# Two weight loads change their DMA queue in a four-layer graph network

## The chip, the cores and the metric

The kernel runs on all 8 cores of one Trainium2 chip. Each core works on 4 of the 32 graphs and loads its own copy of the weights; the cores do not talk to each other. The metric is the device time of the slowest core in microseconds (us). The profile is of one execution; its page is of the slowest core, core 7, and the other cores can be asked for singly.

## The reference, cut to what matters

Each graph has 256 nodes with 128 features (x) and a 256x256 adjacency (adj). Four layers follow each other, each with a LayerNorm and a ReLU ahead and a residual behind. The change touches loads that the first two layers use.

```python
h = relu(layernorm(x))                       # layer 0
norm = (sum(adj, -1) + 1e-6) ** -0.5
f_hom = adj @ ((h @ theta) * norm) * norm
f_het = h @ W_h
gate = sigmoid(h @ W_t + b_t)
x = x + elu(gate * f_hom + (1 - gate) * f_het)
h = layernorm(relu(layernorm(x))) * gamma + beta   # layer 1
L = eye - s_out * adj * s_in
x = x + softplus(h @ W_self + (L @ h) @ W_neigh)
...                                          # layer 2: neighbour sum and an MLP with RMSNorm
...                                          # layer 3: graph attention with 8 heads
```

## The kernel before, in words

A core holds four graphs, numbered 0 to 3. The work of each engine is a list written out by hand: every step is a small function (with its waits on semaphores in it), and the lists at the end of each engine's part call the steps of the four graphs in an interleaved order. An engine does its list strictly in order; a step that waits holds everything behind it on that engine.

Loads are issued from two engines. SyncE (SP) issues through `load` (L265): for each graph first `x_in` (128 KB, semaphore `x_loaded`), then the adjacency `A` (256 KB, semaphore `adj_in`), for graphs 0 to 3; then seven short vectors into `short_rows` (gamma, beta, q_w, k_w, b1, rms_w, fc_b; semaphore `i_short`), then `w_neigh` (`i_l1`), `w1`, `rmsw_rows`, `fc_w`, `fp_w`, `fp_b`, `w2`, `b2` and three scalars. Behind these SP writes rows of ones and of keys for layer 3 and stores the results. ScalarE (ACT) issues at the head of its list: theta (L507), b_t (L517), w_h (L510), w_t (L513) and w_self (L520); then it loads its table for logarithm and exponential (L523) and starts to compute. theta, w_h and w_t are 64 KB each, side by side in one tile `w_proj`; with b_t they count on one semaphore `i_proj`. w_self is 64 KB and counts on `i_l1` with w_neigh.

The first steps on TensorE (PE), in order: 18 passes of warm-up matmuls (`keep_warm`, L1593; a float32 product is two passes), `adj_transpose(0)` (L1644, waits for A of graph 0), `transpose0(0)` (L1581), `project(0, 0)`, `adj_transpose(1)`, `project(0, 1)`, `adj_transpose(2)`, `transpose0(1)`, `prep_short` (L1598) and `hop0(0)`. `project` (L1655 to L1664) multiplies the rows by theta, w_h and w_t at once:

```python
if r == 0:
    pe.wait_ge(i_proj, LOADED * 4)
    pe.wait_ge(columns_ready[p], C_0)
...
mm(layer_banks[p][r][:, 0:3 * D], ht[p][:, r * P:(r + 1) * P], w_proj[:, :], stop=False)
```

`prep_short` turns the seven short vectors into columns and waits for all seven (`i_short`, 7 loads). `hop0` is the product of layer 0 with the adjacency; it waits for `y`, which ScalarE writes in `project_scaled` (L667), and that needs the roots of the degrees, which VectorE (DVE) prepares in `degrees` (L1091, L1092) behind `stats0(1)` (L1067, which waits for x of graph 1). Products, transposes and evacuations of float32 tiles share lines: L1577 is the helper of all matmuls, so `project(0, 0)` is the row with `ps_s<-w_proj,ht`, `hop0(0)` the row with `ps_s<-y,AT`.

On VectorE `prep_l1` (L981) adds w_self and w_neigh and waits for both loads; behind it in the list stand the gate product of graph 0 and the rest of layer 0. No other step reads w_self.

Of the kernel before, what the change touches and what calls it, by code (L numbers as in the profile page):

```python
# [14 lines left out]
def four_layer_gnn_kernel(nc, x, adj, theta, w_h, w_t, b_t, gamma, beta, w_self, w_neigh, epsilon,  # L15
# [8 lines left out]
    B, N, D = x.shape  # L24
# [15 lines left out]
    LOADED = 16  # L40

    adj_v = adj.rearrange("b n m -> (b n) m").rearrange("(t r p) m -> t p r m", r=R, p=P)
    x_v = x.rearrange("b n d -> (b n) d").rearrange("(t r p) d -> t p r d", r=R, p=P)
# [12 lines left out]
    with ctx:  # L56
        def sb(name, shape, dt=fp32):
            return ctx.enter_context(nc.sbuf_tensor(name, shape, dt))

        def graph_sb(name, shape, dt=fp32):  # L60
            return [sb(f"{name}{p}", shape, dt) for p in range(GRAPHS)]

        def sem(name):
            return ctx.enter_context(nc.semaphore(name))

        def graph_sem(name):
            return [sem(f"{name}{p}") for p in range(GRAPHS)]
# [11 lines left out]
        w_proj = sb("w_proj", [P, 3 * D])  # L79
        bt_pad = sb("bt_pad", [P, D])  # L80
        w_l1 = sb("w_l1", [P, 2 * D])
        w_self_sb = sb("w_self_sb", [P, D])
# [38 lines left out]
        A = graph_sb("A", [P, R, N])  # L121
        AT = graph_sb("AT", [P, HALVES, N])
        x_in = graph_sb("x_in", [P, R, D])
# [66 lines left out]
        i_proj = sem("i_proj")  # L190
        i_l1 = sem("i_l1")
# [23 lines left out]
        adj_in = graph_sem("adj_in")  # L215
        x_loaded = graph_sem("x_loaded")
# [45 lines left out]
        @block.sync  # L262
        def _(sp):
            def load(dst, src, semaphore):
                sp.dma_start(dst, src).then_inc(semaphore, LOADED)  # L265

            def row(vector):
                return vector.rearrange("(a n) -> a n", a=1)

            def load_graph(p):  # L270
                load(x_in[p][:, :, :], x_v[p], x_loaded[p])
                load(A[p][:, :, :], adj_v[p], adj_in[p])

            load_graph(0)
            load_graph(1)
            load_graph(2)
            load_graph(3)
            for k, vector in enumerate((gamma, beta)):
                load(short_rows[k:k + 1, :], row(vector), i_short)
            for k, vector in enumerate((q_w, k_w)):  # L280
                load(short_rows[2 + k:3 + k, :], vector.rearrange("d a -> a d"), i_short)
            load(short_rows[4:4 + HB, :], b1.rearrange("(b p) -> b p", p=P), i_short)
            load(short_rows[4 + HB:4 + 2 * HB, :], rms_w.rearrange("(b p) -> b p", p=P), i_short)
            load(short_rows[4 + 2 * HB:4 + 2 * HB + HEADS, :], fc_b.rearrange("(h e) -> h e", e=P), i_short)
            load(w_l1[:, D:2 * D], w_neigh, i_l1)
            load(w1_sb[:, :], w1, i_w1)
            load(rmsw_rows[:, :], row(rms_w).to_broadcast([P, HID]), i_w1)
            load(fc_sb, fc_w, i_heads)
            load(fp_sb[:, :, 0:D], fp_w.rearrange("(h e) d -> e h d", e=P), i_heads)
            load(fpb_rows[:, :], row(fp_b).to_broadcast([P, D]), i_heads)  # L290
            load(w2_sb[:, :, :], w2.rearrange("(b p) d -> p b d", p=P), i_mlp)
            load(b2_rows[:, :], row(b2).to_broadcast([P, D]), i_mlp)
            load(eps_col[:, :], epsilon.to_broadcast([P, 1]), i_scalars)
            load(qkb_sb[:, 0:1], row(q_b), i_scalars)
            load(qkb_sb[:, 1:2], row(k_b), i_scalars)

            def mark_rows(i):

                sp.wait_ge(p_pick, 1)
                sp.wait_ge(p_rows, i + 1)  # L300
                for h in range(HEADS):
                    load(key_rows[i][h:h + 2 * GROUP + 1:GROUP, h, :], ones_bf[:, :], keys_ready[i])

            def keys(p):

                sp.wait_ge(p_rows, p % 2 + 1)
                sp.wait_ge(columns_ready[p], C_QK)
                if p >= 2:

                    sp.wait_ge(scored, 2 * UNITS * (p - 1))  # L310
                for part in range(3):
                    if part > 0:
                        sp.wait_ge(qk_split[p], part + 1)
                    load(key_rows[p % 2][ROWS + part:ROWS + part + 1, :, :],
                         qk_cols[p][GROUP * part + HEADS:GROUP * part + 2 * HEADS, :], keys_ready[p])

            def store(p):
                sp.wait_ge(result_ready, p + 1)
                load(out_v[p], x_in[p][:, :, :], stored)

            for i in range(2):
                mark_rows(i)
            for p in range(GRAPHS):
                keys(p)
            for p in range(GRAPHS):
                store(p)
            sp.wait_ge(stored, LOADED * GRAPHS)
# [177 lines left out]
        def _(act):  # L505
            def load_theta():
                act.dma_start(w_proj[:, 0:D], theta).then_inc(i_proj, LOADED)  # L507

            def load_w_h():
                act.dma_start(w_proj[:, D:2 * D], w_h).then_inc(i_proj, LOADED)  # L510

            def load_w_t():
                act.dma_start(w_proj[:, 2 * D:3 * D], w_t).then_inc(i_proj, LOADED)  # L513

            def load_b_t():
                act.wait_ge(p_const, 1)
                act.dma_start(bt_pad[0:1, :], b_t.rearrange("(a n) -> a n", a=1)).then_inc(i_proj, LOADED)  # L517

            def load_w_self():
                act.dma_start(w_self_sb[:, :], w_self).then_inc(i_l1, LOADED)  # L520

            def table_log_exp():
                act.preload_act_table_set("natural_log_exp_and_others")  # L523
# [173 lines left out]

            load_theta()
            load_b_t()
            load_w_h()  # L700
            load_w_t()
            load_w_self()
            table_log_exp()
            log_var(0, 0)
            rstd(0, 0)
# [1366 lines left out]
```

## Time and profile before

| | us |
|---|---|
| median of 3 runs (lowest, highest) | 137.64 (136.99, 137.9) |
| the profiled execution, its own time | 136.57 |
| its span on the slowest core (core 7) | 134.7 |
| spans of the other seven cores | 133.2 to 133.9 |
| PE busy on core 7 | 124.9 (93%) |
| DVE, ACT, POOL busy on core 7 | 113.8, 112.5, 82.7 |
| data moved by DMA on core 7 | 4.66 MB |

The span runs from the first to the last instruction of a core. The time of an execution holds the span and what lies around it. A timeline row gives the start, the duration, the engine, the line, the operation and its tiles; in brackets stands how long the engine was idle before, and what ended the idle time. "SPq" and "ACTq" are DMA issues; the time of such a row is the issue alone, not the transfer.

### The profile page before, as it was taken

The numbers are of one execution on the slowest core, as the hardware profiler recorded it, in microseconds if no ns is written. First come the engines' busy times: TensorE is split into PE (matmuls) and PEld (weight loads), VectorE is DVE, ScalarE is ACT, GpSimd is POOL, SyncE is SP. The second block draws the span as 40 slices with busy tenths as digits, with TensorE's granted clock in tenths as the row PEclk, the third lists the DMA queues.
The fourth block names the chain that finished last, engine by engine and source line by source line (L and its number), as shares of the span: only waits on it lengthen the run. The fifth ranks groups of instructions, "written<-read, shape, count | busy, mean of one in ns | idle before, by whom it ended". The sixth has DMA issues, their size and how long they took to land.

```text
span 134.7 us, 3056 instructions; the slowest of 8 cores (133.2 to 134.7 us)
## 1 busy us (share of the span) xinstructions
PE 124.9 (93%) x895; PEld 110.6 (82%) x895; DVE 113.8 (84%) x496; ACT 112.5 (83%) x342; POOL 82.7 (61%) x125
## 2 busy tenths in 40 slices
PE   4976999999899999998999999999999999999990
PEld 4864888789789979776888897898889898999980
DVE  0648799999998799989999998979999989769841
ACT  0469699985699986799998999999999998997821
POOL 8924181338538029990585289989999988980000
PEclk9999999999999999999999999999999999999997
DMA  3787970000000000000000000000000000000023
GB/s 111 172 250 133 285 206 2 7 2 0 0 5 2 0 0 1 5 7 0 0 4 2 5 0 0 1 2 6 0 4 1 7 0 0 0 0 5 0 62 94
DMA packets 6765, 4.66 MB, mean 35 GB/s; under 512 B 697, under 2 KB 6366, under 8 KB 6750
## 3 DMA queue, kind: packets, MB, share of 16 engines
q1 hardware_dynamic: 6172, 4.22, 11.5%
q10 hardware_dynamic: 578, 0.26, 1.0%
q8 instruction: 7, 0.11, 0.4%
q14 instruction: 8, 0.07, 0.2%
HBM read 3.88 MB, written 0.52 MB: 33 GB/s over the span
## 4 chain that ended last, share of the span: by engine, by line
PE 61%; DVE 13%; POOL 6%; ACT 6%; SPq 5%; issue 4%; DMA 3%; POOLq 0%; DVEq 0%
PE ps_o L1812 21%; PE ps_x L1577 16%; PE ps_s L1577 8%; PE ps_t L1796 7%; SPq L265 5%; PE ps_x L1796 4%; POOL xn L390 3%; DMA short_rows<-L_gnn_fc_b_dram 3%; PE ps_t L1577 3%; DVE st L1067 2%; PE ps_o L1577 2%; PE ps_x L1581 1%; DVE mix L1121 1%; ACT L626 1%; ACT y L587 1%
## 5 line engine op out<-in xcount | busy, mean ns | idle before, releaser
L430 POOL TENSOR_SCALAR S<-S,rc 128x256 f32<-128x256 f32 x56 | 35.1, 644 | 9.1 <-DVE rc L1301 9.0
L1812 PE MATMUL ps_o<-G,ET 128*128 128x128 f32 x256 | 33.6, 276 | 0.0
L1812 PEld LDWEIGHTS ps_o<-G,ET 128*128 128x128 f32 x256 | 31.7, 192 | 0.9 <-issue 0.2
L680 ACT ACTIVATE S<-S,nm 128x256 f32<-128x256 f32 x64 | 31.9, 502 | 0.3 <-DVE S L1295 0.2
L1282 DVE CUSTOM_DVE_ANT_0 S<-ps_s,A 128x256 f32<-128x256 f32 x64 | 24.2, 418 | 1.7 <-issue 1.4
L1295 DVE SCALAR_TENSOR_TENSOR S<-S 128x1024 f32<-128x1024 f32 x16 | 19.4, 1214 | 0.0
L1577 PE MATMUL ps_o<-ident 128*128 128x128 f32 x62 | 11.6, 320 | 1.8 <-POOL ident L337 1.8
L691 ACT ACTIVATE ET<-ps_t 128x512 f32<-128x512 f32 x20 | 11.8, 589 | 1.7 <-PE ps_t L1796 0.9
L680 ACT ACTIVATION_READ_ACCUMULATOR S<-S,nm 128x1 f32 x64 | 12.3, 192 | 0.0
L1577 PE MATMUL ps_s<-key_rows,qk_cols 128*128 128x512 bf16 x32 | 12.1, 383 | 0.1
L1577 PEld LDWEIGHTS ps_o<-ident 128*128 128x128 f32 x62 | 10.4, 232 | 2.1 <-POOL ident L337 1.8
L1796 PE MATMUL ps_t<-ident,S 128*128 128x128 f32 x80 | 12.1, 273 | 0.0
L1796 PEld LDWEIGHTS ps_t<-ident,S 128*128 128x128 f32 x80 | 9.5, 141 | 0.7 <-POOL S L430 0.2
L390 POOL TENSOR_SCALAR xn<-x_in,mv,rs 128x128 f32<-128x128 f32 x4 | 3.5, 882 | 7.2 <-ACT rs L552 7.2
L523 ACT ACT_TABLE_LOAD x4 | 5.1, 1283 | 3.2 <-issue 3.2
L1796 PE MATMUL ps_x<-ident,S 128*128 128x128 f32 x48 | 7.2, 273 | 0.0
L646 ACT ACTIVATE G<-ps_x 128x512 f32<-128x512 f32 x12 | 7.0, 586 | 0.0
L1577 PE MATMUL ps_x<-y,AT 128*128 128x128 f32 x48 | 6.7, 282 | 0.1
L1577 PEld LDWEIGHTS ps_x<-w_sb,G 128*128 128x128 f32 x48 | 5.6, 192 | 1.2 <-issue 1.2
L1577 PE MATMUL ps_x<-w_sb,G 128*128 128x128 f32 x48 | 6.1, 280 | 0.3 <-ACT G L631 0.2
L1577 PE MATMUL ps_x<-w_high,zt_high 128*128 128x512 f32 x12 | 6.1, 508 | 0.0
L1577 PEld LDWEIGHTS ps_x<-y,AT 128*128 128x128 f32 x48 | 5.8, 191 | 0.3 <-ACT y L667 0.2
(253 smaller groups left out, 343.8 us busy)
## 6 DMA issues: line engine op xcount, KB each, us to landing
A<-adj_dram SPq DMA_DIRECT2D x4, 256.0 KB, 6.6
x_in<-x_dram SPq DMA_DIRECT2D x4, 128.0 KB, 6.5
w_sb<-L_gnn_W_dram SPq DMA_DIRECT2D x2, 256.0 KB, 5.8
G<-L_gnn_fc_w_dram SPq DMA_DIRECT2D x1, 512.0 KB, 6.4
G<-L_gnn_fp_w_dram SPq DMA_DIRECT2D x1, 512.0 KB, 7.5
out_dram<-x_in SPq DMA_DIRECT2D x4, 128.0 KB, 1.9
rmsw_rows<-L_gnn_rms_weight_dram SPq DMA_DIRECT2D x1, 256.0 KB, 5.6
key_rows<-ones_bf SPq DMA_DIRECT2D x16, 1.5 KB
```

What stands on the lines that cost most here:

```text
L265: sp.dma_start(dst, src).then_inc(semaphore, LOADED)
L390: last = pool.tensor_scalar(xn[p][:, r, :], src[:, r, :], mv[p][:, r, 0:1], rs[p][:, r:r + 1], ALU.subtract, ALU.mult)
L430: last = pool.tensor_scalar(weights, weights, rc[n % RING][:, k:k + 1], 1.0, ALU.mult, ALU.mult)
L523: act.preload_act_table_set("natural_log_exp_and_others")
L646: act.activation(G[p][:, k // 2, 4 * (k % 2):4 * (k % 2) + 4, :].rearrange("p h d -> p (h d)"), feature_banks[p][k % 2][:, :], ACT.Copy).t ...
L680: ins = act.activation(scores_, scores_, ACT.Exp, bias=nm[n % RING][:, k:k + 1], scale=-1.0, accum_out=sm[n % RING][:, k:k + 1])
L691: act.activation(ET[j][:, :, :].rearrange("p a n -> p (a n)"), turn_banks[p][j][:, :], ACT.Copy)\
L1282: last = dve.tensor_tensor_reduce(S[n % RING][:, j, i, :], ps_s[i][:, j * N:(j + 1) * N], A[p][:, i, :], 1.0, 3e38, ALU.add, ALU.min, mx[n ...
L1295: dve.scalar_tensor_tensor(out=flat, in0=flat, scalar=SLOPE, in1=flat, op0=ALU.mult, op1=ALU.min)\
L1577: return pe.matmul(dst, left, right, start=start, stop=stop)
L1796: last = pe.transpose(turn_banks[p][j][:, m * N + i * P:m * N + (i + 1) * P], S[n % RING][:, j, i, m * P:(m + 1) * P], ident[:, :])
L1812: last = pe.matmul(ps_o[:, i * D:(i + 1) * D], ET[j][:, m, i * P:(i + 1) * P], G[p][:, m, h, :], start=(h == 0 and i == 0 and m == 0), sto ...
```

## The change

SP loads x of graph 0, then w_h, then the adjacency of graph 0; graphs 1 to 3 follow as before. w_self goes to SP's queue behind the seven short vectors and ahead of w_neigh. ScalarE's queue keeps theta, b_t and w_t. The semaphores and the steps that wait for them stay as they are.

```diff
-            load_graph(0)
+            load(x_in[0][:, :, :], x_v[0], x_loaded[0])
+            load(w_proj[:, D:2 * D], w_h, i_proj)
+            load(A[0][:, :, :], adj_v[0], adj_in[0])
             load_graph(1)
             load_graph(2)
             load_graph(3)
...
             load(short_rows[4 + 2 * HB:4 + 2 * HB + HEADS, :], fc_b.rearrange("(h e) -> h e", e=P), i_short)
+            load(w_self_sb[:, :], w_self, i_l1)
             load(w_l1[:, D:2 * D], w_neigh, i_l1)
...
-            def load_w_h():
-                act.dma_start(w_proj[:, D:2 * D], w_h).then_inc(i_proj, LOADED)
-
...
-
-            def load_w_self():
-                act.dma_start(w_self_sb[:, :], w_self).then_inc(i_l1, LOADED)
...
             load_theta()
             load_b_t()
-            load_w_h()
             load_w_t()
-            load_w_self()
             table_log_exp()
```

## Rows read from the trace of the kernel before

**Rows 1.** The page of core 7: its first line.
```profile
span 134.7 us, 3056 instructions; the slowest of 8 cores (133.2 to 134.7 us)
```

**Rows 2.** Spans and granted TensorE clock by core: three of the eight.
```profile
core 2: 133.4 us, clock 0.996
...
core 5: 133.2 us, clock 1.000
...
core 7: 134.7 us, clock 0.994
```

**Rows 3.** Timeline of PE on core 7: project(0, 0), prep_short, hop0(0).
```profile
8.45 0.88 PE L1577 MATMUL ps_s<-w_proj,ht 128*128 128x384 f32 x2 [0.86 <-ACT ht L556]
...
12.84 0.23 PE L1598 MATMUL ps_t<-ident,short_rows 20*128 20x20 f32 x1 [1.26 <-DMA short_rows<-L_gnn_fc_b_dram]
13.01 1.16 PE L1577 MATMUL ps_s<-y,AT 128*128 128x128 f32 x8
```

**Rows 4.** Timeline of PE on core 5: adj_transpose(0), project(0, 0), hop0(0).
```profile
5.42 0.60 PE L1644 MATMUL ps_s<-ident,A 128*128 128x128 f32 x4
...
8.17 0.91 PE L1577 MATMUL ps_s<-w_proj,ht 128*128 128x384 f32 x2 [1.62 <-DMA w_proj<-L_gnn_W_t_dram]
...
11.53 1.16 PE L1577 MATMUL ps_s<-y,AT 128*128 128x128 f32 x8
```

**Rows 5.** Timeline of PE on core 2: adj_transpose(0), project(0, 0), hop0(0).
```profile
5.85 0.74 PE L1644 MATMUL ps_s<-ident,A 128*128 128x128 f32 x4
...
7.89 0.88 PE L1577 MATMUL ps_s<-w_proj,ht 128*128 128x384 f32 x2 [0.85 <-ACT ht L556]
...
11.59 1.16 PE L1577 MATMUL ps_s<-y,AT 128*128 128x128 f32 x8
```

**Rows 6.** Timeline of ScalarE on core 7: three of its loads and the table load.
```profile
1.82 0.36 ACTq L510 DMA_DIRECT2D w_proj<-L_gnn_W_h_dram  x1
2.21 0.45 ACTq L513 DMA_DIRECT2D w_proj<-L_gnn_W_t_dram  x1
2.68 0.46 ACTq L520 DMA_DIRECT2D w_self_sb<-L_gnn_W_self_dram  x1
3.17 1.28 ACT L523 ACT_TABLE_LOAD   x1 [3.17 <-issue]
```

**Rows 7.** Timeline of SP on core 7: loads of graph 0, of graph 3, and fc_b.
```profile
0.73 0.44 SPq L265 DMA_DIRECT2D x_in<-x_dram  x1
1.23 0.47 SPq L265 DMA_DIRECT2D A<-adj_dram  x1
...
3.79 1.39 SPq L265 DMA_DIRECT2D x_in<-x_dram  x1
5.22 1.05 SPq L265 DMA_DIRECT2D A<-adj_dram  x1
...
8.67 0.33 SPq L265 DMA_DIRECT2D short_rows<-L_gnn_fc_b_dram  x1
```

**Rows 8.** Stretches of core 7: busy time by engine, PEclk, DMA share, GB/s.
```profile
6.00:7.00 1.00, 0.92 (x6) 0.87 (x6) 0.69 (x1) 0.00 (x0) 1.00 (x1) 1.00 1.08 286
...
9.00:10.00 1.00, 1.00 (x9) 0.83 (x8) 0.62 (x2) 0.90 (x5) 0.00 (x0) 1.00 0.44 146
```

**Rows 9.** Timeline of DVE on core 2: stats0(1) and prep_l1.
```profile
7.90 0.49 DVE L1067 BATCH_NORM_STATS2 st<-x_in 128x6 f32<-128x128 f32 x2 [1.66 <-DMA x_in<-x_dram]
...
13.31 0.28 DVE L981 TENSOR_TENSOR w_l<-w_self_sb,w_l 128x128 f32<-128x128 f32 x1
```

**Rows 10.** Waits of PE on core 7 up to 40 us: its only DMA row.
```profile
PE ps_t L1598 <- DMA short_rows<-L_gnn_fc_b_dram: 1.3, 1, 1.3
```

**Rows 11.** Tile w_l on core 2: the issue of w_neigh, and the time to its landing.
```profile
L265 SPq DMA_DIRECT2D w_l<-L_gnn_W_neigh_dram x1: 362/362/362, 7.3 to 7.3; - x1
...
DMA to landing us min/median/max: 5.2/5.2/5.2
```

**Rows 12.** Tile A on core 2: from the issue of the four adjacencies to their landing.
```profile
DMA to landing us min/median/max: 2.8/6.8/8.0
```

## The prediction

> **What bounds the kernel now.** I read the page first: the span is 134.7 us on the slowest core and 133.2 us on the fastest [rows 1]. The engines are busy nearly throughout on all cores, so the question is what the slow core does differently. Then I took the list of cores [rows 2] and set beside it, from each core's timeline of PE, the start of hop0(0): 11.53 us on core 5 [rows 4], 11.59 on core 2 [rows 5], 13.01 on core 7 [rows 3]. Span less start gives 133.2 - 11.53 = 121.7, 133.4 - 11.59 = 121.8 and 134.7 - 13.01 = 121.7 us. The reader is to see that the whole kernel behind hop0(0) takes the same 121.7 us on a fast and on a slow core. So the time is the start of hop0(0) on the latest core, plus 121.7, plus what lies around the span (136.57 - 134.7 = 1.9 us). Only the first 13 us can be won or lost, as long as no later load becomes late.
>
> Three things can hold hop0(0).
>
> The short vectors: prep_short stands ahead of it in PE's list. On core 7 PE is idle 1.26 us until fc_b has landed, at 12.84, and hop0(0) starts 0.17 us behind [rows 3]. This is what holds the slowest core.
>
> The projection: on core 5 project(0, 0) waits 1.62 us for w_t, until 8.17, and hop0(0) starts 3.36 us behind that, at 11.53 [rows 4]. On cores 2 and 7 project(0, 0) waits for ht instead, 0.85 us each [rows 3, 5]; on core 2 it comes 2.04 us behind the start of adj_transpose(0), 5.85 [rows 5].
>
> x of graph 1: on core 2 VectorE is idle 1.66 us until it has landed, at 7.90 [rows 9]; the degrees stand behind it, and hop0(0) starts 11.59 - 7.90 = 3.69 us later.
>
> **Part by part.** *w_t on ScalarE.* It is the fourth load of that queue, issued at 2.21, and becomes the third, issued where w_h was, at 1.82: 0.39 us earlier, and with 64 KB less ahead of it in its queue. On core 5 up to 1.62 us of waiting can go. What is late next there is ht: adj_transpose(0) at 5.42 plus core 2's 2.04 gives 7.46, so project(0, 0) could come 0.7 us earlier. On core 7 this is worth nothing, since it waits for ht already.
>
> *w_h on SP.* It puts one issue of 0.47 us and the gap of 0.03 us to the next (1.23 to 1.75 is the usual pitch of these issues) ahead of the adjacency of graph 0, and 64 KB ahead of everything in SP's queue [rows 7]. In bytes, 64 KB take 0.23 us at the 286 GB/s of the busiest stretch and 0.45 us at the 146 GB/s of a slack one [rows 8]. So the adjacency and x of graph 1 come 0.2 to 0.5 us later; I take 0.35. For the adjacency there is cover: on core 2 the first lands at 1.23 + 2.8 = 4.0 us [rows 7, 12], and PE comes to it at 5.85, behind its warm-up matmuls [rows 5]. With 0.35 us more it is still 1.5 us early. On core 7, where adj_transpose(0) starts later, project(0, 0) would move from 8.45 to 8.8, and its hop0(0) could then start at 8.8 + 3.36 = 12.2, still ahead of 13.01. For x of graph 1 there is none on core 2: 7.90 + 0.35 + 3.69 = 11.94, 0.35 us later than now, but 1.1 us ahead of core 7. It doesn't make the slowest core.
>
> *The short vectors.* They are what counts on the slowest core. SP issues the last of them at 8.67 and it lands at 12.84 [rows 3, 7], 4.2 us behind its issue, while the adjacency of graph 0 took 2.8 us on core 2 [rows 12]: it stands in line behind the adjacencies, and SP is itself held ahead of them (the issue of x of graph 3 takes 1.39 us in place of 0.47, that of its adjacency 1.05) [rows 7]. So I cost it by the bytes that the DMA engines move before it, not by SP's issues. Before: 4 x 384 KB for the graphs, and theta, w_h, w_t and w_self, 256 KB. After: the same without w_self. Those 64 KB less are worth 0.23 to 0.45 us by the two rates above; bounds from both sides are a gain of 0.45, and a loss of 0.5, if the issue slot and not the bytes decides. I take the value of the nearer, busy stretch and round it up, 0.3, as SP is held by full queues on this core.
>
> By the Trainium skill ("DMA: Bandwidth & Descriptors", "Issuing engines are not separate DMA queues") loads from any engine run on the same 16 DMA engines and interleave, so that a second issuing engine saves only issue time. The stretch from 6 to 7 us with a DMA share of 1.08 agrees for the time when queues are full [rows 8]; by that rule w_h costs as much on either queue and the gain is the 0.23 us of w_self alone, and if instead ScalarE's queue had room of its own, w_h would add 0.23 on SP's queue and the sum would be nothing.
>
> *w_self, and w_neigh behind it.* w_self now waits for the graphs, and w_neigh comes two issues later, about 1.0 us. prep_l1 needs both. On core 2 w_neigh lands at 7.3 + 5.2 = 12.5 and prep_l1 runs at 13.31 [rows 9, 11], a cover of 0.8 us. Counted in bytes nothing changes for w_neigh (both weights were ahead of it or beside it before), counted in issues it is 0.2 us late. Behind prep_l1 on VectorE stand the gate product and with it the rest of layer 0, so each tenth would count; I take nothing. The loads behind w_neigh (w1, the heads, the scalars) come 1.0 us later by issues at most; PE waits for no DMA but fc_b up to 40 us [rows 10], so they have some cover, and I take nothing.
>
> *ScalarE's two issues.* 0.36 and 0.46 us of issues go, and with their gaps the table load starts 0.9 us earlier than 3.17 [rows 6]. What is late next is x of graph 0 and then the transpose on PE behind the adjacency, so this is hidden on all cores: nothing.
>
> *Sum.* On core 7 fc_b lands at 12.84 - 0.3 = 12.5, hop0(0) starts at 12.7, the next limits are 12.2 (projection) and 7.86 to 7.9 + 0.35 + 3.69, about 11.9 (x of graph 1). Span 12.7 + 121.7 = 134.4, execution 136.3 against 136.57. The runs shown have a median 1.07 us above the profiled execution; by the same difference I forecast 137.64 - 0.3 = 137.3 us, no more than 0.2% off, and this kernel's measurement can tell about 1% (1.4 us) from no change.
>
> **The rivals.** *The late core becomes like the others.* The late start of core 7 may come from two queues pressing at once: SP is held for 0.92 + 0.58 = 1.5 us at the loads of graph 3 [rows 7], and on the other cores hop0(0) starts near 11.6. If the relief of ScalarE's queue ends that, the latest core starts at about 11.6: 1.4 us earlier, 136.2. For it: the excess 1.5 us matches the lateness, 13.01 - 11.53. Against it: SP's queue itself gets longer, which works the other way, and some core of eight is likely to be unlucky. Chance 0.12.
>
> *SP's queue is the bottleneck.* If the two queues are served by turns of their own, or if issues decide, w_h and its slot come on top of everything that SP loads: fc_b is issued at 8.67 + 0.51 and lands at 13.35. Then hop0(0) starts 0.5 us later and the time is 138.1, slower. It decides from the point at which fc_b lands later than 12.84 on the latest core. For it: the landing follows the issue on the core with the latest issue. Against: on core 7 the engines are full in the stretch before. If the hold of 1.5 us at the graph-3 loads comes a second time for the extra load, it is 139.1. Chance 0.2, of which 0.05 for more than 1% slower.
>
> *Layer 1's weights arrive late.* w_self or w_neigh lands behind prep_l1 and VectorE stands in front of the gate product. For it: two issues are 1.0 us and core 2 has 0.8 us of cover [rows 9, 11]. Against it: its landing has been set by the queue (5.2 us behind the issue), not by the issue. It decides once the landing moves by more than the cover, and the price is the 0.2 us on top; with the same on the latest core most of the gain is gone: 137.5. Chance 0.06.
>
> That w_t comes earlier is sure to do little for the metric, as the slowest core doesn't wait for it; that is in the forecast.
>
> **How the numbers follow.** Forecast (137.3, its own range 137.0 to 137.6) 0.62; late core cured 0.12; SP's queue 0.2; layer 1's weights 0.06. Faster by over 1% (below 136.26) takes the second case: 0.12. Slower by over 1% (above 139.0): 0.05. The rest, 0.83, is within 1%. The range reaches from the cured core, 136.2, to the slot lost in full, 138.1.
>
> **What would show it.** In the profile after: w_t no longer ends a wait of PE on any core; project(0, 0) follows ht at about 2 us behind adj_transpose(0), near 7.5 to 8 us on most cores; hop0(0) still starts 0.17 us behind prep_short on the latest core, at about 12.7; span less start of hop0(0) is still 121.7. It is wrong if fc_b lands later than now on the latest core, if VectorE idles in front of prep_l1, or if that difference of 121.7 grows, which would mean that a load behind the graphs is late.

## The result and the profile after

The changed kernel took 139.62 us (median of 4 runs, 139.32 to 139.77) against 137.67 us for the kernel before on the same chip: a ratio of 1.0127, 95% interval 1.0085 to 1.0169. Ratios, here and below, use only executions in the faster of the two states that the chip shows, and are not the quotients of the medians printed beside them. By the medians it is slower by 1.95 us, and the time lies above the predicted range. The profiled execution took 139.32 us; starts and landings are read from the profiled execution of each kernel.

The page of the kernel after, its first line, and then the list of cores (span, mean granted TensorE clock), to be held against [rows 1, 2]:

```profile
span 137.2 us, 3056 instructions; the slowest of 8 cores (134.0 to 137.2 us)
```

```profile
...
core 4: 134.0 us, clock 1.000
core 5: 135.2 us, clock 0.998
core 6: 136.8 us, clock 1.000
core 7: 137.2 us, clock 0.999
```

All eight cores got slower, core 7 by 2.5 us, core 4 by only 0.5 (133.5 before). The timeline of PE says where. On core 7 (start us, us; adj_transpose(0), project(0, 0), project(0, 1), prep_short, hop0(0); the code lines of PE stand some five lower than before):

```profile
7.75 1.11 PE L1639 MATMUL ps_s<-ident,A 128*128 128x128 f32 x4 [1.70 <-DMA A<-adj_dram]
...
10.16 1.62 PE L1572 MATMUL ps_s<-w_proj,ht 128*128 128x384 f32 x2 [0.44 <-ACT ht L553]
...
12.85 1.38 PE L1572 MATMUL ps_s<-w_proj,ht 128*128 128x384 f32 x2
...
15.04 0.23 PE L1593 MATMUL ps_t<-ident,short_rows 20*128 20x20 f32 x1
15.37 1.16 PE L1572 MATMUL ps_s<-y,AT 128*128 128x128 f32 x8
```

Two things are new beside [rows 3]. PE now stands idle 1.70 us for the adjacency of graph 0, which before was there when PE came to it (adj_transpose(0) then began at 6.13 with no wait). And a projection takes 1.62 us, where the same two matmuls took 0.88. prep_short, which held this core before, waits for nothing any more. Hop0(0) starts 2.36 us later, 15.37 against 13.01, and the rest of the kernel is what it was: 137.2 - 15.37 = 121.8 us. On seven cores this difference lies between 121.6 and 121.9; core 5 is taken up at the end of this section.

The same timeline on core 4, the fastest:

```profile
7.00 0.66 PE L1639 MATMUL ps_s<-ident,A 128*128 128x128 f32 x4 [1.43 <-DMA A<-adj_dram]
...
8.95 0.88 PE L1572 MATMUL ps_s<-w_proj,ht 128*128 128x384 f32 x2 [0.85 <-ACT ht L553]
...
12.27 1.16 PE L1572 MATMUL ps_s<-y,AT 128*128 128x128 f32 x8
```

It waits for the adjacency nearly as long as core 7, but its projection takes 0.88 us, and adj_transpose(0) to hop0(0) takes 12.27 - 7.00 = 5.27 us; core 7 needs 15.37 - 7.75 = 7.62. Had core 7 run like core 4 from the landing on, hop0(0) would have started at 7.75 + 5.27 = 13.02, where it started before. By this estimate the late adjacency on this core is paid by the vectors' old wait, and what the time shows is the 2.35 us of slow matmuls. It takes for granted that the vectors were there by then; the trace does not show when they landed on core 7.

That those are the lower clock is read from core 1, where the record shows it. Its stretches (busy time by engine, PEclk, DMA share, GB/s):

```profile
9.00:10.00 1.00, 0.42 (x2) 0.32 (x3) 0.86 (x5) 0.86 (x6) 0.00 (x0) 1.00 0.51 161
11.00:12.00 1.00, 1.00 (x6) 1.00 (x5) 0.73 (x3) 0.66 (x3) 0.00 (x0) 0.50 0.64 102
14.00:15.00 1.00, 0.91 (x7) 0.64 (x6) 0.89 (x7) 1.00 (x6) 0.28 (x1) 1.00 1.09 225
```

PE is busy 0.42 of the microsecond from 9 to 10, the granted clock is 0.50 (1.2 GHz) at 11 to 12 while PE is busy without a gap, and 1.00 (2.4 GHz) again at 14. On core 7 the record reads 1.00 in every stretch up to 16 us, this one among them:

```profile
11.00:12.00 1.00, 1.00 (x5) 0.70 (x4) 1.00 (x7) 0.00 (x0) 0.00 (x0) 1.00 0.43 90
```

There only the durations, 1.62 against 0.88, and the later starts show the drop. Six of the eight cores show such slow matmuls. The length of the gap does not decide it: on cores 4 and 5 PE idles 1.43 and 1.55 us and project(0, 0) takes 0.88, on core 2 it idles 0.65 us and takes 1.62. What decides is not shown.

The chain that ended last, core 7 (start us, us, what), has the adjacency's transfer as its first long piece:

```profile
1.75 5.96 DMA A<-adj_dram
7.75 1.13 PE ps_s L1639 x4
8.90 0.84 ACT AT L529 x4
10.16 2.05 PE ps_s L1572 x4
```

The transfer takes 5.96 us from an issue at 1.75. On core 2, tile A, from the issue of the four adjacencies to their landing:

```profile
DMA to landing us min/median/max: 4.9/5.2/5.5
```

Before, the quickest of the four, graph 0's, took 2.8 [rows 12]; now none takes under 4.9. Over the cores the adjacency of graph 0 lands at 6.7 to 7.7 us instead of 4.0 to 6.1. The issue moved by about 0.5 us (on core 7 from 1.23 to 1.75), the landing by 1.6 to 3.4 us by core.

Two smaller rows. On core 7 the waits of DVE up to 40 us name these DMAs and no others (in total, times, longest):

```profile
DVE st L1062 <- DMA x_in<-x_dram: 3.0, 1, 3.0
DVE sums L1081 <- DMA A<-adj_dram: 1.8, 1, 1.8
```

prep_l1 is not among them, nor on any other core, so w_self and w_neigh come in time. On core 5, where span less hop0(0) is 135.2 - 12.38 = 122.8, PE's timeline shows where the extra microsecond lies:

```profile
18.77 0.63 PE L1599 MATMUL ps_t<-ident,w_sb 128*128 128x128 f32 x4 [1.01 <-DMA rmsw_rows<-L_gnn_rms_weight_dram]
```

### The profile page after: what moved, and what is told of

The parts are those of the page before. It is cut to its first block, busy times and chain, and to the rows that moved or that the text cites. A ratio compares the mean times of both kernels' runs of the same rounds, so it can differ in the third digit from the quotient of the medians.

```text
span 137.2 us, 3056 instructions; the slowest of 8 cores (134.0 to 137.2 us)
## 1 busy us (share of the span) xinstructions
PE 127.3 (93%) x895; PEld 112.3 (82%) x895; DVE 114.3 (83%) x496; ACT 112.1 (82%) x342; POOL 82.3 (60%) x125
## 3 DMA queue, kind: packets, MB, share of 16 engines
q1 hardware_dynamic: 6460, 4.35, 13.3%
## 4 chain that ended last, share of the span: by engine, by line
PE 64%; DVE 19%; ACT 6%; DMA 4%; issue 3%; SPq 1%; DVEq 0%
PE ps_o L1807 21%; PE ps_x L1572 16%; PE ps_s L1572 10%; PE ps_t L1791 6%; DMA A<-adj_dram 4%; PE ps_x L1791 4%; PE ps_t L1572 3%; DVE st L1062 2%; PE ps_o L1572 1%; DVE S L1277 1%; DVE xn L1075 1%; DVE G L1225 1%; DVE mix L1116 1%; PE ps_x L1576 1%; DVE S L1290 1%
## 5 line engine op out<-in xcount | busy, mean ns | idle before, releaser
L1572 PE MATMUL ps_s<-key_rows,qk_cols 128*128 128x512 bf16 x32 | 12.1, 383 | 0.3 <-DMA key_rows<-qk_cols 0.3
L1791 PE MATMUL ps_t<-ident,S 128*128 128x128 f32 x80 | 12.1, 273 | 0.0
```

The costliest lines, as they stand in the source:

```text
L1572: return pe.matmul(dst, left, right, start=start, stop=stop)
L1791: last = pe.transpose(turn_banks[p][j][:, m * N + i * P:m * N + (i + 1) * P], S[n % RING][:, j, i, m * P:(m + 1) * P], ident[:, :])
```

## The experiments

The theory after the result: the loss is w_h's place ahead of the adjacency; the adjacency comes late, PE falls idle behind its warm-up, and on most cores it then drops to the lower clock. The rivals: w_self in SP's queue, the bytes of w_h and not its place, or the competition with w_t. Each ratio is against the kernel before, run on the same chip in the same session, with its 95% interval.

**Which part costs.** The change without w_self's part (e7), w_self's part alone (e4), and the whole change with w_h one place later (e2):

```diff
 e7_w_h_only: kernel after, but
+load_w_self()                                    # ScalarE again
-load(w_self_sb[:, :], w_self, i_l1)
 e4_w_self_only: kernel before, but
+load(w_self_sb[:, :], w_self, i_l1)              # SP, ahead of w_neigh
-load_w_self()
 e2_w_h_behind_adj: kernel after, but
 load(x_in[0][:, :, :], x_v[0], x_loaded[0])
-load(w_proj[:, D:2 * D], w_h, i_proj)
 load(A[0][:, :, :], adj_v[0], adj_in[0])
+load(w_proj[:, D:2 * D], w_h, i_proj)
```

> The kernel before with w_h moved to SP between x and adjacency of graph 0, and w_self left on ScalarE. Theory (w_h's place is the whole cause): adjacency at 6.5 to 8 us, time 1.0 to 1.5% above before, as with the whole change. Rival (w_self behind the graphs carries part of the loss): time less than 0.7% above before.

> The kernel before with w_self alone moved to SP behind the short vectors; w_h stays on ScalarE. Theory: the 64 KB less ahead of fc_b are worth 0.2 to 0.4 us, VectorE doesn't wait in front of prep_l1, time 137.2 to 137.6. Rival (w_self behind the graphs makes layer 1 late): VectorE idles in front of prep_l1, time 138.2 and more.

> The changed kernel with w_h behind the adjacency of graph 0 instead of ahead of it; ScalarE's queue stays short. Theory (w_h's place ahead of the adjacency is the cause): the adjacency lands at 4.0 to 6.1 us as before the change, PE's idle time there goes, time 136.8 to 137.8. Rival (the longer SP queue or w_self behind the graphs is the cause): the time stays at 139.0 to 139.7.

Measured: e7 139.99 us, 1.0184 (1.0122 to 1.0246); e4 137.66, 1.0007 (0.9963 to 1.0051); e2 137.22, 0.9976 (0.9939 to 1.0014). w_h's move has the whole loss, w_self's none, and one place later in the same queue the loss is gone, with the same bytes in both queues. The gain that was expected of e4, 0.2 to 0.4 us by an earlier fc_b, did not come. PE on core 2 in e2:

```profile
5.66 0.60 PE L1639 MATMUL ps_s<-ident,A 128*128 128x128 f32 x4
...
7.56 0.88 PE L1572 MATMUL ps_s<-w_proj,ht 128*128 128x384 f32 x2 [0.85 <-ACT ht L553]
...
11.20 1.16 PE L1572 MATMUL ps_s<-y,AT 128*128 128x128 f32 x8
```

No wait for the adjacency, and hop0(0) 0.4 us earlier than before [rows 5]. The metric doesn't gain, since other cores are late there for another reason. Core 5 of e2:

```profile
7.70 0.44 PE L1576 MATMUL ps_s<-ident,xn 128*128 128x128 f32 x2 [1.57 <-DVE xn L1075]
...
8.70 1.62 PE L1572 MATMUL ps_s<-w_proj,ht 128*128 128x384 f32 x2 [0.34 <-ACT ht L553]
...
13.63 1.16 PE L1572 MATMUL ps_s<-y,AT 128*128 128x128 f32 x8
```

Here PE idles 1.57 us for the normalised x, and again the next projection takes 1.62. So the lower clock is not peculiar to a late adjacency: cores 3 to 5 of e2 and core 1 of e4 show it with an early one, and their hop0(0) starts at 13.3 to 13.6.

**Place or bytes.** The kernel before with 0.5 KB put between x and adjacency of graph 0 (e3), and with x of graph 0 loaded in two halves, no byte more (e5):

```diff
 e3_slot_only
 load(x_in[0][:, :, :], x_v[0], x_loaded[0])
+load(short_rows[0:1, :], row(gamma), i_short)    # was behind the graphs
 load(A[0][:, :, :], adj_v[0], adj_in[0])
 e5_x_in_halves (stats0(0) waits for both halves)
+load(x_in[0][:, 0, :], x_v[0][:, 0, :], x_loaded[0])
+load(x_in[0][:, 1, :], x_v[0][:, 1, :], x_loaded[0])
 load(A[0][:, :, :], adj_v[0], adj_in[0])
```

> The kernel before with the load of gamma (0.5 KB) moved from behind the graphs to between x and adjacency of graph 0: an issue slot and a third place in the queue without the 64 KB. Theory (bytes of w_h ahead of the adjacency in a slow stretch of the DMA): the adjacency lands 0.3 to 0.5 us later than before, most of it hidden by the warm-up matmuls, time 137.5 to 138.2. Rival (the third place in SP's queue is what is slow): adjacency at 6.5 us and more on most cores, time 139 and more.

> The kernel before with x of graph 0 loaded in two halves of 64 KB, so that the adjacency of graph 0 is the third load of SP's queue with no byte more ahead of it. Theory (the third place in the queue is what makes the adjacency late, as a 0.5 KB load in front of it did, not bytes): it lands at 6 to 8 us instead of 4 to 6, PE waits 0.3 to 2 us for it, time 0.8 to 1.5% above before. Rival (bytes, or one DMA engine blocked by the short load of the earlier run): the adjacency lands within 0.5 us of before, time within 0.4%.

Measured: e3 138.93, 1.0105 (1.0042 to 1.0169); e5 138.90, 1.0108 (1.0062 to 1.0153). The adjacency lands at 6.0 to 8.1 and 5.6 to 7.85. PE on core 2 of e3:

```profile
8.13 0.66 PE L1645 MATMUL ps_s<-ident,A 128*128 128x128 f32 x4 [2.08 <-DMA A<-adj_dram]
...
10.08 1.62 PE L1578 MATMUL ps_s<-w_proj,ht 128*128 128x384 f32 x2 [0.85 <-ACT ht L557]
...
14.93 1.16 PE L1578 MATMUL ps_s<-y,AT 128*128 128x128 f32 x8
```

The same core in e5 waits 2.32 us for the adjacency, its first projection takes 1.62 us, and hop0(0) starts at 14.15. The theory I had by then, 64 KB at the rate of the DMA engines, fell with e3: half a kilobyte in that place does nearly what 64 KB do. What counts is that the adjacency is the third load of its queue instead of the second. The third load is also issued later, at 1.6 to 1.75 us instead of 1.23; place and time of issue go together in all these runs, and which of them decides is not shown.

**What the third place meets.** Stretches of half a microsecond on core 5 (columns as above; the last two are DMA share and GB/s): before, after, e5, and the kernel before with the adjacency ahead of x (e6, below).

```profile
3.00:3.50 0.50, 0.50 (x5) 0.50 (x3) 0.06 (x1) 0.22 (x1) 0.50 (x2) 1.00 1.16 350
3.50:4.00 0.50, 0.50 (x4) 0.50 (x4) 0.46 (x4) 0.50 (x1) 0.50 (x4) 1.00 1.04 243
4.00:4.50 0.50, 0.50 (x4) 0.50 (x4) 0.21 (x3) 0.50 (x1) 0.50 (x3) 1.00 0.60 121
```

```profile
2.50:3.00 0.50, 0.50 (x4) 0.50 (x4) 0.00 (x0) 0.50 (x1) 0.50 (x1) 1.00 1.04 303
3.00:3.50 0.50, 0.50 (x4) 0.50 (x3) 0.00 (x0) 0.50 (x1) 0.50 (x2) 1.00 0.18 37
3.50:4.00 0.50, 0.50 (x4) 0.50 (x4) 0.26 (x2) 0.06 (x1) 0.50 (x4) 1.00 0.48 59
```

```profile
2.50:3.00 0.50, 0.50 (x4) 0.50 (x4) 0.00 (x0) 0.00 (x0) 0.50 (x1) 1.00 0.37 92
3.00:3.50 0.50, 0.50 (x5) 0.50 (x3) 0.00 (x0) 0.36 (x1) 0.50 (x2) 1.00 0.27 60
```

```profile
4.00:4.50 0.50, 0.50 (x4) 0.50 (x4) 0.00 (x0) 0.43 (x1) 0.50 (x3) 1.00 1.04 240
4.50:5.00 0.50, 0.50 (x5) 0.50 (x3) 0.34 (x2) 0.00 (x0) 0.44 (x3) 1.00 0.62 119
```

After a full start the DMA rate of core 5 falls: to 121 GB/s at 4.0 us before, where x and the adjacency (384 KB) are SP's first two loads; to 37 at 3.0 after, where they are x and w_h (192 KB); below 100 at 2.5 in e5, where they are the two halves (128 KB); to 119 at 4.5 in e6. By then SP has issued at least two more loads in all four. The other cores agree for the kernel after: from 3.0 to 3.5 us all eight move 26 to 92 GB/s. Before, only cores 1, 2, 5 and 7 fall below 130 GB/s between 4.0 and 5.0; the other four stay above 150. So the hole lies at 2.5 to 4.0 us where the first two loads are 128 to 192 KB, and at 4.0 to 5.5, not on every core, where they are 384 KB. What makes the hole is not settled: these runs show its place, not its cause.

> The kernel before with the adjacency of graph 0 first and x of graph 0 second in SP's queue. Theory (the first two loads of the queue run fast, whichever they are): the adjacency lands by 4 us, x by 4.3 us, time within 0.5% of before. Rival (what counts is bytes ahead, at the same rate for all): x lands 0.9 us later than before, at 4.3 us too, but the adjacency at 3.2 us and never waited for; time the same. A time over 0.5% above before speaks against both, for x as the limit.

```diff
 e6_adj_first
+load(A[0][:, :, :], adj_v[0], adj_in[0])
 load(x_in[0][:, :, :], x_v[0], x_loaded[0])
-load(A[0][:, :, :], adj_v[0], adj_in[0])
```

Measured: e6 137.35, 1.0001 (0.9958 to 1.0043). The adjacency lands at 4.1 to 5.3 and x at 4.5 to 5.7, later than expected; the normalised x then holds PE to 7.74 or 7.77 on all cores, two of them drop to the lower clock, and hop0(0) starts at 12.1 to 13.7. Either order of the first two gives the same time.

**Competition with the other queue.** The kernel after with w_t moved too (e12), and the kernel before with the adjacency of graph 0 issued first by ScalarE (e10):

```diff
 e12_no_w_t_beside: kernel after, but
 load(A[0][:, :, :], adj_v[0], adj_in[0])
+load(w_proj[:, 2 * D:3 * D], w_t, i_proj)
-load_w_t()
 e10_adj_on_act: kernel before, but
-load(A[0][:, :, :], adj_v[0], adj_in[0])         # on SP
+act.dma_start(A[0][:, :, :], adj_v[0]).then_inc(adj_in[0], LOADED)
 load_theta()
```

> The changed kernel with w_t moved as well, from ScalarE to SP behind the adjacency of graph 0, so that nothing of ScalarE's queue is moved beside the adjacency (only theta and b_t, done by 3 us). Theory (the third load of SP's queue starts into a hole of the DMA, whatever ScalarE's queue does): the DMA moves under 130 GB/s from 3 to 4 us, the adjacency lands at 6 to 7.7 us as after the change, time 1 to 1.6% above before. Rival (the adjacency is late because it shares the engines with the third load of ScalarE's queue): it lands by 5 us and the time is within 0.5% of before.

> The kernel before with the adjacency of graph 0 issued by ScalarE, first in its queue, ahead of theta; SP then has x of graph 1 second. Theory (the first loads of each queue run fast): the adjacency lands by 4.5 us and x of graph 1 by 5 us (6.5 to 7.9 before); w_t lands up to 2 us later than before (8.1 to 10), and project(0, 0) waits for it: time 0 to 1% above before. Rival (place is a matter of SP's queue alone): the adjacency lands as after the change, at 6.5 us and more.

Measured: e12 138.53, 1.0075 (1.0017 to 1.0133), between the two times expected; e10 138.17, 1.0151 (1.004 to 1.0261). e12, core 5:

```profile
3.00:3.50 0.50, 0.50 (x5) 0.50 (x3) 0.00 (x0) 0.09 (x1) 0.50 (x2) 1.00 0.25 48
```

The hole stays without w_t, and the adjacency lands at 5.85 to 6.6, between after (6.7 to 7.7) and before (4.0 to 6.1). By the medians over the cores (5.15, 6.3 and 7.1 us) place gives 1.2 us and sharing with ScalarE's third load 0.8, read from one execution each. The profiled execution of e12 is the fastest of its ten (136.5): PE waits 0.2 to 0.9 us for the adjacency on seven cores, yet every first projection takes 0.88 or 0.89 us. It shows the landing, not the loss of the other executions. In e10 the adjacency lands at 4.3 to 5.5 as the first of ScalarE's queue, and x of graph 1, now the second of SP's, at 5.2 to 6.2 instead of 6.5 to 7.9; but theta and w_t stand behind 256 KB, and on core 7:

```profile
8.74 1.14 PE L1581 MATMUL ps_s<-w_proj,ht 128*128 128x384 f32 x2 [0.34 <-DMA w_proj<-L_gnn_W_t_dram]
...
13.75 1.16 PE L1581 MATMUL ps_s<-y,AT 128*128 128x128 f32 x8
```

Five of eight cores are at the lower clock there. The loss is larger than the 0 to 1% expected, though its interval reaches into that.

By the Trainium skill ("DMA: Bandwidth & Descriptors", "Queues, rings and completion order") each DMA engine drains one queue's ring in order and takes the queues that have work by turns. That fits the early x of graph 1 in e10 and the 0.8 us of e12. By it the 0.5 KB of e3 should cost next to nothing, and e3 measured 1.05%.

**The clock by itself.** The kernel after with seven more warm-up matmuls, which cover the gap (e1), and the kernel before with four fewer, which opens one with the adjacency as early as before (e9):

```diff
 e1_after_warm7: kernel after, in PE's list ahead of adj_transpose(0)
+keep_warm(1)                                     # seven of these
 e9_warm5: kernel before, at the same place
-keep_warm(1)                                     # four of the nine
```

> The changed kernel with seven more warm-up matmuls in front of adj_transpose(0), so that PE works on until the adjacency lands (7.1 to 7.7 us in the changed kernel) instead of idling 1.1 to 1.7 us. Theory (the late adjacency costs mainly through PE's clock: half-speed passes until some 14 us): passes of project(0, 0) take 0.81 to 0.88 us per pair on all cores, hop0(0) on the latest core at about 13.0 instead of 15.37, time 137.3 to 137.8. Rival (the delay of the adjacency itself is the price, the clock is a side effect): no more than 0.5 us gained, time 139.1 to 139.7.

> The kernel before with five warm-up matmuls in front of adj_transpose(0) instead of nine: the adjacency lands as before (4.0 to 6.1 us), but PE stops at about 4.2 and idles until it lands, as it does after the change. Theory (an idle gap there costs PE's clock, apart from any delay of the adjacency): project(0, 0) and (0, 1) run at 1.5 to 1.6 us per pair of passes on several cores, hop0(0) on the latest core at 13.5 to 15, time 0.4 to 1.5% above before. Rival (the gap costs nothing by itself): time within 0.3% of before, or faster by the earlier start of adj_transpose(0) (down to 4.2 instead of 5.85).

Measured: e1 137.98, 1.0064 (1.0025 to 1.0104); e9 137.89, 1.0106 (1.0031 to 1.0182). PE on core 5 of e1, on core 3 of e9, and on core 3 of the kernel before:

```profile
7.83 0.61 PE L1639 MATMUL ps_s<-ident,A 128*128 128x128 f32 x4
...
9.74 0.88 PE L1572 MATMUL ps_s<-w_proj,ht 128*128 128x384 f32 x2 [0.85 <-ACT ht L553]
...
13.06 1.16 PE L1572 MATMUL ps_s<-y,AT 128*128 128x128 f32 x8
```

```profile
5.25 1.12 PE L1644 MATMUL ps_s<-ident,A 128*128 128x128 f32 x4 [0.90 <-DMA A<-adj_dram]
...
7.84 1.65 PE L1577 MATMUL ps_s<-w_proj,ht 128*128 128x384 f32 x2 [0.62 <-DMA w_proj<-L_gnn_W_t_dram]
...
13.39 1.16 PE L1577 MATMUL ps_s<-y,AT 128*128 128x128 f32 x8
```

```profile
8.75 0.91 PE L1577 MATMUL ps_s<-w_proj,ht 128*128 128x384 f32 x2 [0.35 <-DMA w_proj<-L_gnn_W_t_dram]
...
12.11 1.16 PE L1577 MATMUL ps_s<-y,AT 128*128 128x128 f32 x8
```

In e1 every core shows 0.88 for the projection and 5.2 to 5.3 us from adj_transpose(0) to hop0(0): the late adjacency alone. In e9 the adjacency is early and adj_transpose(0) starts at 5.25 (before: 5.84 on this core). From project(0, 0) to hop0(0) it then takes 13.39 - 7.84 = 5.55 us, before 12.11 - 8.75 = 3.36, with PE busy all the way: 2.2 us of slow matmuls without a late load. So the gap by itself costs time; five of the eight cores show it. How much of the whole loss that is stays open: hop0(0) on the latest core is 13.85 in e9, against 13.01 before and 15.37 after the change, while the ratio of e9 is near that of the change. That ratio is taken against a median of 136.21 for the kernel before, where the other sessions had 137.2 to 137.7. By e1 about half of the loss goes if the gap is covered, a little less than expected; the intervals of e1 and of the whole change overlap, so the half is rough. What stays in e1 is the later start, of which the longer warm-up is a part (7.83 on core 5 against 7.11 in the kernel after), and core 7, whose adjacency landed at 9.51.

**Two tries to gain.** e2 with prep_short behind project(1, 1) (e8), so that hop0(0) does not wait for the vectors; and the kernel before with three more warm-ups and GpSimd's prep_rows(1) moved behind normed_rows(2, 0), which takes it from beside VectorE's first normalisation (e11):

```diff
 e8_prep_short_later: e2, in PE's list
-prep_short()                                     # ahead of hop0(0)
+prep_short()                                     # behind project(1, 1)
 e11_rows_later_warm3: kernel before
-prep_rows(1)                                     # GpSimd, ahead of normed_rows(2, 0)
+prep_rows(1)                                     # behind it
+keep_warm(1)                                     # three of these
```

> w_h behind the adjacency and w_self behind the short vectors, as in the second run, and prep_short moved on PE from ahead of hop0(0) to behind project(1, 1). Theory (behind the clock and the adjacency, fc_b's landing holds hop0(0) on some cores): hop0(0) no longer waits for fc_b and starts at 11.0 to 11.5 on cores at full clock; the latest core is set by cores at half clock (about 13.5), so the time gains 0.2 to 0.5 us against the second run, 136.6 to 137.1. Rival (fc_b is what sets the latest core): 1 us and more, below 136.3.

> The kernel before with three more warm-up matmuls in front of adj_transpose(0) and GpSimd's second memset of key rows (5.8 to 7.6 us) moved behind its first normalisation, so that it doesn't lie beside VectorE's normalisation of graph 0 (2.1 us instead of 0.8 on one core before). Theory (the latest core is one whose PE idles between adj_transpose(0) and project(0, 0) and falls to the lower clock): all cores run project(0, 0) at 0.81 to 0.88 us, hop0(0) on the latest core at 12.0 to 12.5, time 136.0 to 136.8, 0.5 to 1% below before. Rival (the latest core is set by fc_b's landing): no gain, or a loss of up to 0.6 us by the longer warm-up.

Measured: e8 137.62, 1.0013 (0.9968 to 1.0057); e11 136.88, 1.0049 (1.0005 to 1.0092). Both missed. In e8 hop0(0) starts at 11.05 to 12.0, but span less start grows to 123.0 to 123.9 on cores 0 to 3 (121.9 to 122.2 on the others). The waits of PE on core 3 of e8, from 11 to 40 us:

```profile
PE ps_t L1599 <- DMA rmsw_rows<-L_gnn_rms_weight_dram: 0.9, 1, 0.9
PE ps_t L1606 <- DMA fpb_rows<-L_gnn_fp_b_dram: 0.8, 1, 0.8
```

On these cores the time is given back to the next two loads. In e11 all cores keep the full clock and hop0(0) starts at 11.7 to 12.6, but span less start is about 0.6 us longer on seven cores; why is not settled. No kernel of the study is shown to be faster than the one before.

## Why the prediction was wrong

*The model of the time held.* Span is the start of hop0(0) on the latest core plus 121.7: 15.37 + 121.8 after. It was to be wrong if 121.7 grew; it did on core 5, by 1.0 us for rmsw_rows. So "the loads behind w_neigh, nothing" holds on seven cores of eight, the slowest among them.

*w_t.* As forecast, no core waits for it any more, and the time doesn't follow.

*w_h on SP: the step that failed.* I took 0.35 us (0.2 to 0.5) for the adjacency and a cover of 1.5 us by PE's warm-up. The landing on core 2 moved from 4.0 to 6.7 us, some 2.6 us, and PE fell idle 0.65 to 1.7 us by core. The cover was read from core 2 alone; on core 7 the adjacency landed at 6.09 before and adj_transpose(0) began at 6.13, so the slowest core had none. I had priced the move in bytes and one issue. By e3 and e5 its price is the third place in the queue instead of the second, with 0.5 KB ahead or with none added. A hint of it in the profile of before is the fall from 350 to 121 GB/s at 4 us on core 5; the rates that the sum used are whole microseconds from 6 us on [rows 8].

*What a gap of PE costs.* This was no term of the sum at all. I carried a late adjacency on as a shift of PE's timeline; but the projections behind the gap ran at the lower clock (1.62 for 0.88 us), 2.35 us on core 7, and e9 shows slow projections without a late adjacency.

*The short vectors.* They were to land 0.3 us earlier. Only core 5 shows the landing after: the weight load of prep_short waits there 0.26 us, to 12.15, where before it waited to 11.35. That is 0.8 us later, though SP issued fc_b at 7.62 instead of 8.20; so on the one core that shows it this term had the wrong sign. On core 7 prep_short is passed at 15.04 without a wait, so the landing there did not set the time. The relief of ScalarE's queue did nothing for the metric.

*x of graph 1.* It was to come 0.35 us later. By core it came 0.8 us earlier to 1.6 us later, and it did not set the slowest core.

*w_self and ScalarE's issues.* Nothing, as taken: e4 gives 1.0007, and VectorE waits for no DMA at prep_l1.

*The rivals.* "SP's queue is the bottleneck" had the right sign and the right place, the slot that w_h takes, but it followed the slot to fc_b and priced it at one issue, 138.1, or with a second hold 139.1. The slot was paid much earlier in the queue, by the adjacency. The late core was not cured (core 7 again, and core 6), and layer 1's weights were not late. More than 1% slower, which is what came, had been given a chance of 0.05.

The rule that the prediction weighed, from the Trainium skill ("DMA: Bandwidth & Descriptors", "Issuing engines are not separate DMA queues"), has w_h costing as much on either queue. The runs disagree at the start of this kernel: w_h alone moved costs 1.84% (e7), and the whole change with w_h one place later in the same queue costs nothing (e2).

## What to carry to other kernels

Price a load that is put into a queue by the place it takes from the load that is needed first, not by its bytes alone, and look at the DMA rate in half microseconds around that place. Where PE is covered by warm-up work, read off when the cover ends and compare it with the landing on every core: a gap there costs the idle time, and it can cost slow matmuls behind it as well, which on the slowest core here were the larger part. On the slowest core compare the durations of like instructions, not only the waits.

## What was not expected of the hardware

- On core 5 the DMA rate falls to 121 GB/s at 4.0 us before (from 350) and to 37 at 3.0 us after (from 303), though later loads are issued. After the change all eight cores show it. Its cause is open.
- Half a kilobyte in front of a 256 KB load delayed its landing from 4.0 to 6.1 us to 6.0 to 8.1 us (e3).
- A gap of PE of 0.9 us behind a shortened warm-up (e9, core 3) was followed by projections of 1.65 and 1.48 us in place of 0.91 and 0.81. Gaps of 1.43 and 1.55 us (cores 4 and 5 after) were followed by 0.88.
- The granted clock of the record can read 1.00 while like instructions take nearly twice as long (core 7 after: 1.62 us for 0.88); there the durations tell it, and the record does not.
